# Delta attention: the second half of each output projection moved into the next step, separate PSUM banks while the pipeline fills, gates computed in one block with the first steps

### Which function is being tuned?

```python
mixed = concat(q, k, v)                      # from x @ W_qkvz, z is kept apart
conv = silu(causal_conv4(mixed))             # four taps along the sequence
beta = sigmoid(b); g = -exp(A_log) * softplus(a + dt_bias); alpha = exp(g)   # b, a from x @ W_ba
q = l2norm(repeat(q)) / sqrt(128); k = l2norm(repeat(k))
def step(S, (q_t, k_t, v_t, a_t, b_t)):
    S = S * a_t
    S = S + k_t (x) ((v_t - S.k_t) * b_t)
    return S, S.q_t
og = o * silu(z)
og = og * rsqrt(mean(og * og) + eps) * norm_weight
x = layernorm(x + og @ W_out)
```

### What does the change do?

- The gates no longer have a stage of their own. Their loads, products and functions stand inside the block of `gated_delta`, between the parts of steps 0 and 1: TensorE makes the logits between `project(0, 1)` and `project(0, 2)` (into `wide`), and the running sums between `project(1, 1)` and `project(1, 2)` (into `kb` and `eb`). Their temporary arrays lie in slots of V that are not used yet.
- While the pipeline fills (blocks 0 to 8), the v half of a projection goes to banks b0 and b1 instead of f0 and f1. Steps 0 to 7 have orders of their own on each engine: four projections, four first taps, both convolutions, then the rest of the step.
- `project_y(·, 1)` and `add_y(·, 1)` of a block are done one step later, between `key_products` and `merge_left`; there is one more step (74). `outputs` moves behind `merge_right`. In the last ten blocks the second half of y goes to banks f0 and f1.
- On VectorE the product N moves from `scaled_decays` to `attention`, and `join` and `gate` come before `attention`. On ScalarE `keep_yb` comes before `root_norms`. In the draining steps `project_z` and `silu_z` come before `sum_squares` and `root_o`. V has nine slots instead of eight.

The diff, cut to its core:

```diff
-        delta_gates(nc, G, tag, d, c_all, b_all, c_rows)
...
-    STEPS = BLOCKS + BACK
-    SLOTS, STATS = 8, 16
+    STEPS = BLOCKS + BACK + 1
+    SLOTS, V_SLOTS, STATS = 8, 9, 16
...
+        front = lambda n, j: f[j % 2] if j < 2 or n >= BACK else b2[j % 2]
+        apart = lambda n: n + BACK + 1 >= BLOCKS
+        ybank = lambda n, two, t: f[t % 2] if two and apart(n) else b2[t % 2]
...
+                sp.dma_start(w_ba[:, :, :], d["a1_w_ba"]).then_inc(z["w_ba_here"], 16)
+                fetch_front(0)
...
+                fetch_front(1)
+                sp.wait_ge(z["ct_kept"], 1)
...
+                fetch_sums(0)
                 sp.wait_ge(z["set_up"], 1)
-                fetch_sums(0)
-                fetch_front(0)
-                fetch_front(1)
...
+                first_tap(0, 0)
+                first_tap(0, 1)
+                gate_functions()
+                first_tap(0, 2)
+                first_tap(0, 3)
+                silu_conv(0)
+                for k in range(1, MERGE):
+                    for j in range(4):
+                        first_tap(k, j)
+                    if k == 1:
+                        decay(0)
+                    root_norms(k - TURN)
+                    keep_v(k - TURN)
+                    silu_conv(k)
+                    decay(k)
+                for k in range(MERGE, STEPS):
...
+                whole_convolution(0, 0)
+                gate_logits()
+                log_decays()
+                running_sums()
+                whole_convolution(0, 1)
+                dve.wait_ge(z["const_here"], 80)
+                for k in range(1, MERGE):
+                    whole_convolution(k, 0)
+                    whole_convolution(k, 1)
+                    if k == 1:
+                        decays(0)
+                    take_norms(k - TURN)
+                    norms(k - TURN)
+                    scaled_decays(k - TURN)
+                    attention(k - TURN)
+                    decays(k)
...
                         convolve(new, 0, 3)
+                    if is_block(late):
+                        add_y(late, 1)
                     if is_block(turn):
                         norms(turn)
+                        scaled_decays(turn)
+                    if is_block(merge):
+                        join(merge)
                     if is_block(back):
                         gate(back)
                     if is_block(turn):
-                        scaled_decays(turn)
                         attention(turn)
-                    if is_block(merge):
-                        join(merge)
...
+                        convolve(new, 1, 3)
                     if is_block(back):
                         scales(back)
                         add_y(back, 0)
-                    if is_block(new):
-                        convolve(new, 1, 3)
-                    if is_block(back):
-                        add_y(back, 1)
...
-                    if j % 2 == 0 and (n or j):
-                        pe.wait_ge(z["convolved"], 2 * n + j // 2)
+                    if j == 0 and n:
+                        pe.wait_ge(z["convolved"], 2 * n - 1 if n <= BACK else 2 * n)
+                    if j == 2 and n:
+                        pe.wait_ge(z["convolved"], 2 * n if n < BACK else 2 * n + 1)
...
                         norm_sums(turn)
                         key_products(turn)
-                    if is_block(back):
-                        outputs(back)
+                    if is_block(late):
+                        project_y(late, 1)
                     if is_block(merge):
                         merge_left(merge)
                     if is_block(turn):
                         turn_v(turn)
                     if is_block(merge):
                         merge_right(merge)
+                    if is_block(back):
+                        outputs(back)
                     if is_block(new):
                         project(new, 2)
                         project(new, 3)
+                    elif is_block(merge):
+                        project_z(merge)
                     if is_block(back):
                         sum_squares(back)
                         project_y(back, 0)
-                    if is_block(merge):
+                    if is_block(new):
                         project_z(merge)
-                    if is_block(back):
-                        project_y(back, 1)
```

More of the change, by code:

```diff
@@ L2715, in add_y, with gate_logits, log_decays @@
                     last.then_inc(z["y_taken"], 1)
-                for k in range(STEPS):
-                    new, turn, merge, back = k, k - TURN, k - MERGE, k - BACK
+                def gate_logits():
+                    for u in range(2):
+                        dve.wait_ge(z["logits_made"], u + 1)
+                        last = dve.tensor_copy(ba[:, u * TILES // 2:(u + 1) * TILES // 2, :], pl[u])
+                    last.then_inc(z["logits_kept"], 1)
+                def log_decays():
+                    dve.wait_ge(z["gates_here"], 48)
+                    dve.wait_ge(z["logits_kept"], 1)
+                    step(dve.tensor_tensor(gx, ba[:, :, NV:2 * NV], rows(dt[:, :], TILES), ALU.add))
+                    dve.scalar_tensor_tensor(ge, gx, -1.0, gx, ALU.mult, ALU.max).then_inc(z["sized"], 1)
+                    dve.wait_ge(z["g_exped"], 1)
+                    dve.tensor_scalar(gu, ge, 1.0, None, ALU.add).then_inc(z["summed"], 1)
+                    dve.wait_ge(z["summed"], 1)
+                    step(dve.scalar_tensor_tensor(ge, gu, -1.0, ge, ALU.add, ALU.subtract))
+                    dve.wait_ge(z["logged"], 1)
+                    step(dve.reciprocal(gu, gu))
+                    step(dve.tensor_tensor(ge, ge, gu, ALU.mult))
+                    step(dve.tensor_tensor(gln, gln, ge, ALU.subtract))
+                    step(dve.scalar_tensor_tensor(gx, gx, 0.0, gln, ALU.max, ALU.add))
+                    step(dve.tensor_scalar(a_log[:, :], a_log[:, :], -1.0, None, ALU.mult))
+                    step(dve.tensor_tensor(gx, gx, rows(a_log[:, :], TILES), ALU.mult))
+                    dve.tensor_copy(by_pass(g_all.rearrange("p (n j) -> p n j", j=2 * TPB)), by_head(gx)).then_inc(z["g_made"], 1)
+                    dve.wait_ge(z["beta"], 1)
+                    step(dve.tensor_copy(by_pass(b_all[:, :, :]), by_head(ba[:, :, 0:NV])))
@@ new lines, in running_sums, with whole_convolution @@
+                def running_sums():
+                    dve.wait_ge(z["c_made"], 1)
+                    dve.tensor_copy(flat, kb[:, :]).then_inc(z["c_kept"], 1)
+                    dve.wait_ge(z["c_turned"], 1)
+                    dve.tensor_copy(cT, eb[:, :].rearrange("p (q i) -> p q i", i=P)).then_inc(z["ct_kept"], 1)
+                def whole_convolution(n, pair_):
+                    for back_by in range(1, TAPS):
+                        convolve(n, pair_, back_by)
+                whole_convolution(0, 0)
@@ L2719, in _ @@
+                for k in range(MERGE, STEPS):
+                    new, turn, merge, back, late = k, k - TURN, k - MERGE, k - BACK, k - BACK - 1
                     if is_block(new):
```

177 lines of the change are left out of this document (88 added, 89 removed).

### What does the profiler show before the change?

How to read it: one execution, slowest core, us unless ns; L and a number is a source line. 1 busy time by engine, 2 the same in 40 slices (tenths; PEclk the granted TensorE clock), 3 DMA queues, 4 the chain that set the end, 5 groups by cost and what they waited for, 6 DMA issues and landing times. The chain is left out here.

```text
span 6017.5 us, 85022 instructions
## 1 busy us (share of the span) xinstructions
PE 5110.7 (85%) x33760; PEld 3336.7 (55%) x33760; DVE 3175.7 (53%) x5487; ACT 2053.5 (34%) x2774; POOL 776.1 (13%) x1208
## 2 busy tenths in 40 slices
PE   8259995699999999987788888883899998778798
PEld 5135553366666666664556666662555554444454
DVE  7852223678888888834315565565322226554422
ACT  3211112555555555532324445441111112323211
POOL 2000000243434344320100000000000002000000
PEclk7569996899999999977589999995899998788899
DMA  2014441112121212111000000000344431000133
GB/s 59 24 53 123 126 123 35 48 45 57 45 57 45 57 45 59 43 27 36 17 9 8 8 8 16 8 8 22 95 123 125 123 115 29 30 22 19 35 121 108
DMA packets 384722, 324.42 MB, mean 54 GB/s; under 512 B 238372, under 2 KB 279594, under 8 KB 383328
## 3 DMA queue, kind: packets, MB, share of 16 engines
q1 hardware_dynamic: 384384, 319.73, 18.3%
HBM read 284.64 MB, written 30.63 MB: 52 GB/s over the span
## 5 line engine op out<-in xcount | busy, mean ns | idle before, releaser
L558 DVE TENSOR_TENSOR f_act_g<-f_act_g,f_pu 128x512 f32<-128x512 f32 x288 | 197.8, 687 | 1093.2 <-ACT f_act_g L526 1093.2
L526 ACT ACTIVATE f_act_g<-f_pg 128x512 f32<-128x512 f32 x288 | 171.8, 597 | 1368.7 <-PE f_pu L480 1368.6
L2649 DVE SCALAR_TENSOR_TENSOR g_y<-a_f,a_cw,g_y 128x504 f32<-128x504 f32 (+2 forms) x768 | 526.8, 728 | 170.5 <-ACT g_y L2534 166.6
L2759 PE MATMUL a_f<-g_xT,a_w 128*128 128x512 f32 x1024 | 496.2, 630 | 84.8 <-DVE g_y L2649 63.2
L497 PE MATMUL f_py<-f_w_out,f_hidden 128*128 128x256 f32 x2304 | 551.1, 382 | 6.8 <-DVE f_hidden L563 6.8
L480 PE MATMUL f_pg<-g_xT,f_w_in 128*128 128x512 f32 x1152 | 550.0, 600 | 0.0
L497 PEld LDWEIGHTS f_py<-f_w_out,f_hidden 128*128 128x128 f32 x2304 | 439.8, 191 | 194.8 <-issue 140.0
L480 PE MATMUL f_pu<-g_xT,f_w_in 128*128 128x512 f32 x1152 | 544.2, 595 | 0.0
L480 PEld LDWEIGHTS f_pu<-g_xT,f_w_in 128*128 128x128 f32 x1152 | 220.4, 191 | 278.9 <-issue 278.9
L2759 PEld LDWEIGHTS a_f<-g_xT,a_w 128*128 128x128 f32 x1024 | 199.5, 201 | 301.1 <-issue 250.8
L2711 DVE SCALAR_TENSOR_TENSOR g_x_tok<-a_b,a_scale,g_x_tok 128x256 f32<-128x256 f32 x512 | 224.2, 479 | 177.2 <-PE a_b L2858 171.2
(11 more groups left out here) (477 smaller groups left out, 8995.5 us busy)
## 6 DMA issues: line engine op xcount, KB each, us to landing
f_w_in<-in_f_in_w SPq DMA_DIRECT2D x288, 256.0 KB, 2.9
f_w_out<-in_f_out_w SPq DMA_DIRECT2D x288, 128.0 KB, 2.0
f_scale<-f_comb SPq DMA_DIRECT2D x280, 128.0 KB, 3.1
f_scale<-f_comb SPq DMA_DIRECT2D x76, 256.0 KB, 3.3
a_c_row<-c_rows SPq DMA_DIRECT2D x128, 128.0 KB, 3.1
a_w<-in_a_w SPq DMA_DIRECT2D x16, 512.0 KB, 4.1
n_blocks<-a_N SPq DMA_DIRECT2D x256, 32.0 KB, 1.6
a_Nd<-n_blocks SPq DMA_DIRECT2D x64, 128.0 KB, 2.3
```

What stands on the lines that cost most here:

```text
L558: dve.tensor_tensor(act_g[u][:, :], act_g[u][:, :], pu[u][:, :], ALU.mult).then_inc(gated, 1)
L2649: last = dve.scalar_tensor_tensor(out, v3(f[j % 2][:, :], SEQ)[:, :, 0:SEQ - back_by], cw[(n // NBLK) % 2][:, j, TAPS - 1 - back_by:TAPS - ...
L2759: last = pe.matmul(f[j % 2][:, :], w[u][:, c, j * P:(j + 1) * P], G.xT[:, c, (n % NBLK) * BLK:(n % NBLK + 1) * BLK], start=(c == 0), stop= ...
```

### What were the times without the change?

| what | us |
|---|---|
| median of three runs (6003.39 to 6015.74) | 6009.46 |
| the profiled execution | 6019.31 |
| its span | 6017.5 |
| TensorE busy in the span | 5110.7 |
| VectorE busy in the span | 3175.7 |
| ScalarE busy in the span | 2053.5 |

### Did it help?

Faster: a run takes 2.4% less time than it did.

The changed kernel takes 5863.23 us (median of 4 runs, 5856.81 to 5872.41), the one before 6006.43 on the same chip: a ratio of 0.9762, 95% interval 0.9742 to 0.9781, so 143 us were won. The forecast was 5870.

The account below looks back on a forecast made before the run. Steady steps were bound by TensorE's work plus waits and lower clock, filling by a chain across engines, draining by TensorE's work from below. Gains of 44 + 48 + 47 = 139 us from the median 6009.46 gave 5870, range 5840 to 5900.

Parts of the forecast that it names:

- the three stretches: Delta attention's gates and filling, steady steps and draining: 44, 48 and 47 us to be won.
- the drain's term: Draining steps: z and the late half fill TensorE's waits; 47 us won, bounds 23 and 70.
- the steady part's: Steady steps: the wait before `sum_squares` shrinks from 25.1 to 5 us; 48 us won, bounds 0 and 64.
- the lower bound of 7.7: Gates: 64 logits matmuls at the higher clock would take 7.7 us, at the lower 13.89; 9 was taken.
- The chain of the gates: Gates: from the end of the logits to the first store of the sums, unchanged at 17.0 us.
- The table loads counted as the row has them: Filling steps: each ScalarE table switch costs 1.30 us, without the skill's further 1.38 us of draining.
- its chain of VectorE and ScalarE in a row: Filling steps: with projections ahead in own banks, VectorE's and ScalarE's work in a row leaves 18.7 us against 20.60.
- The room before `sum_squares`: Steady steps: TensorE reaches `sum_squares` at 12.3 us, the square ends at 11.9, leaving 0.4 us.
- its slower rival: Steady steps: the chain to the gate is late every step, adding 200 us; 6118 us in all, chance 3 in 100.
- a room of its own: Steady steps: `outputs`, taken as 2 us, must fit between 6.0 and 8.7 us after the convolution's start; room 0.7.
- the rival at the higher clock throughout: Draining: steps take 13.0 us, 23 us less than forecast, 5847 us in all; chance 15 in 100.
- the middle, 15.5: Draining step: 15.5 us, taken between 13.0 at the higher clock and 18.1 with waits gone but the clock low.

Follow-up runs that it names:

- e4: Changed kernel with gate logits, decay functions and running sums all ahead of the first projection, copies and convolution; ratio 0.9789 to the kernel before.
- e1: Changed kernel with the third and fourth projections sharing the first pair's two PSUM banks from block 2 on while filling; ratio 0.9831 to the kernel before.
- e6: Changed kernel with ScalarE's root, V copy and exponential of the previous step moved ahead of the SiLU while filling; ratio 0.9721 to the kernel before.
- e10: On top of e6, VectorE's two masked copies of the key products moved behind the gate, ahead of N and A; 5828.47 us, ratio 0.9700 to the kernel before.
- e3: Changed kernel with N and A of the block before computed ahead of join and gate on VectorE again; ratio 1.0025 to the kernel before.
- e2: Changed kernel with the second half of y back in its own step up to block 53; ratio 1.0118 to the kernel before.
- e11: On top of e2, VectorE reads the norms one piece of its convolution earlier; ratio 0.9870 to the kernel before.
- e5: Changed kernel with the draining z projection back behind the first half of the output, its SiLU behind the root; ratio 0.9886 to the kernel before.
- e9: Changed kernel with the late half of the output sharing the first half's two banks in the last ten blocks too; ratio 0.9782 to the kernel before.

### Why was the prediction right?

It named the three stretches, and each gave what its term said, within 5 us: 48.7 for 44, 46.1 for 48, 51.1 for 47. Two of the three sums come out partly by luck, as told below: the drain's term is the middle between two bounds of which the lower was set too low, and the steady part's leaves out a wait that another part of the change happened to cover.

**Gates and filling.** The convolution of step 1 started 43.0 us after the stage, 46.2 forecast. The w landed sooner (projection after 5.0 us, not 5.9), and the logits are the mis-sized term: 7.25 us, under the lower bound of 7.7, where 9 was taken; e4 shows the other end, 13.92. The chain of the gates took 16.9 us for 17.0. Step 1 took 20.2 for 20.4, the next five steps 18.7 on average, as forecast, and store to first copy of M 33.3 for 34.7. The table loads counted as the row has them, at 1.30 us a switch, gave the right step; by the Trainium skill, "ScalarE: Activation LUTs", section "What ACT_TABLE_LOAD costs", which gives about 1.38 us of draining for each switch, the estimate would have been 19 us higher; this trace again does not show them.

What the prediction did not say is how much the own banks and the order on ScalarE need each other. It set the new step against the old one, 18.7 against 20.60; e1 shows that the new order without the banks takes longer than both. And its chain of VectorE and ScalarE in a row was right for this order, but no floor: e6 takes 5 us a step out of it.

**Steady steps.** Waits of 2.6 us were left (5 forecast), and 18.5 us over 54 x 23.60 (16 forecast). Of these 3.2 are a step of 23.66 instead of 23.60; the rest is the clock behind the waits and slower small products. The room before `sum_squares` was mis-sized, 0.15 us for 0.4: TensorE came at 12.35 us after the start of the convolution (12.3 forecast), but the square ended at 12.2 (11.9). That room does decide: with the masks moved behind the gate (e10) 8.3 of the 12.6 us went that e6 lost over 54 x 23.66, and with N and A ahead of it (e3) every step waits. The prediction had such a loss as its slower rival, at 200 us over a steady part that wins nothing; e3 lost 104 against the kernel before (1442.53 against 1338.93) and e2 183.

In a steady step the prediction gave the late half one effect, 1.8 us of room before `sum_squares`, and gave the move of `outputs` a room of its own, but did not ask what `outputs` had covered at its old place. e2 shows it: VectorE's read of the norms ahead of `merge_left`, which the late half covers now. This was not in the sum: of the 229.6 us that e2 lost, 183.8 came back once the norms were read earlier (e11).

**Draining.** The seven steps after the second took 14.78 us on average, 15.5 forecast. 13.0, the rival at the higher clock throughout, was not reached: even at a clock of 1.00 a step takes 14.29. The 13.0 took all of the time at the lower clock for work. In the step that it was read from the earlier trace rows, that time is

```profile
2660.62:2670.86 10.24, 9.19 (x50) 7.35 (x43) 2.90 (x10) 3.35 (x4) 0.00 (x0) 0.50 0.00 0
```

and TensorE works for 9.19 us of it; half of that off 18.13 is 13.5, against a measured 13.82. The rest of the 14.29 is a wait of 0.47 us at `merge_right`, which the prediction put at nothing and the kernel before has as well. In the changed kernel's drain it is

```profile
PE a_eb L2833 <- ACT a_Yb L2490: 3.3, 7, 0.5
```

So the middle, 15.5, took a floor 1.3 us too low and a clock too low, and the two errors went against each other. Five of the seven steps are within 0.1 of 14.29, two near 16 with the clock down for a part, so the case lies between forecast and rival. The rule weighed there, in the Trainium skill, "TensorE: Matmul & The Clock Gate", Part 1, is that activity releases the slow clock. The trace agrees as far as the drain's mean goes (0.94, and 0.79 and 0.88 in e5 and e9, which bring waits back). It does not tell which steps are slow: the same wait of 0.47 us stands in all seven, and the clock fell behind it in two.

**Outside the stage** the profiled run before spent 4212.8 us (6017.5 less 1804.7), the changed one 4201.6, and the nine variants, with the same code there, between 4197 and 4211. The difference of 11 us is of the size of this spread; the medians, 143 us apart, agree with the 145.9 of the stage.

**Open:** why the clock falls behind a pause of 0.2 us in one steady step and not in another. No run here tells that. Three parts of the change were not undone by themselves: the new place of `outputs`, `keep_yb` ahead of `root_norms`, and the single block without own banks. A late half with banks of its own in the steady part was not tried, since no bank is free there.

### What carries over to other kernels?

Parts of a reordering can be worth nothing or less alone: undoing one part cost 230 us (late half) or 150 (VectorE's order) in a stretch where all of them together won 46, so the price of undoing a part is not its share of the gain. Before moving work, list every wait that it covers at its old place and at its new one: `outputs` left a wait bare, and the late half, counted for another wait, happened to cover it. And where the bounding engine comes up with tenths of a microsecond to spare, move whatever small work can go behind the hand-over; 0.8 us of masks moved so gave 8 us, by less busy time and a clock that stayed up, not by less waiting.

### What was not expected of the hardware?

- Pauses of TensorE of 0.12, 0.21 and 0.49 us ahead of `sum_squares` were followed by the lower clock (3.66 us for a product of 1.97), and pauses of 0.20, 0.26 and 0.47 us at the same place were not. With two pauses in every step, of 0.94 and 0.59 us, the mean clock was 0.89 (e2); with a pause of 0.65 us in 47 steps, between the z projection and half of y, and none at `merge_left`, it stayed at 0.99 (e11).
- VectorE's operation on 128x4 numbers takes 0.17 us, and between 0.17 and 0.60 while GpSimd is inverting; N takes 0.68, and mostly 1.0 to 1.2 then. The filling steps of e6 show the sum: 13.6 us before the first inversion begins, 15.0 and 16.1 during it.
- The same 64 matmuls took 13.92 us as the first work of the stage and 7.25 behind two projections (6.05 us together).
